# One fused layer on eight cores: how expert rows, biases and weight loads reach their places

### What is the reference?

```python
xn = layernorm(x)                                  # x: (4, 4096, 1024)
q, k = rope(rmsnorm(xn @ Wq.T + bq)), rope(rmsnorm(xn @ Wk.T + bk))   # 16 heads of 64
v = xn @ Wv.T + bv
pattern = square(q @ k.T / 64) * causal            # no softmax
s = xn + (pattern @ v) @ Wo.T
# 8 experts, the best 2 of each token, softmax over those two
gate = softmax(top2(xn @ gate_w.T + gate_b))
g = silu(sum_e gate[e] * (xn @ expert_w[e] + expert_b[e]))
out = x + s * g
```

### What was edited?

- The expert weights and Wv lie in DRAM in four slices each, and are loaded with one slice per packet: 512 float32 became 128 times the number of rows held, so 2 KB or 4 KB where it was up to 16 KB. The keys and values of a group of 512 queries lie in DRAM by group first, and are loaded in packets of 4 KB where they were up to 16 KB.
- The biases are no longer in the early groups and no longer stored. Each expert tile is stored with a plain DMA, rows in slot order. Late in the attention (24 half rows in groups 206 to 224, eight more between the output pieces) the bias row is copied from PSUM into `y1` in SBUF, and two indirect DMAs gather the token's two expert rows from DRAM and add them onto it.
- The loads of z and x for the output are issued from GpSimd's queue where they were on SyncE's. The expert pieces start at group 64, the output pieces at 222; the weight blocks are issued every third group where it was every fourth.
- In the first 128 steps the cost model may give a diagonal step to ScalarE, which squares it whole, and GpSimd multiplies the mask into its first 128 columns in SBUF.

```diff
-B_FROM, B_TO = 1, 56
-CH_FROM, CH_TO = 66, 204
-O_FROM, O_TO = 226, 316
+CH_FROM, CH_TO = 64, 204
+B_FROM, B_TO = 206, 224
+O_FROM, O_TO = 222, 316
...
-    wv_d = dt("wv", [2, 128, KI * 512], F32, kind="ExternalInput")
+    wv_d = dt("wv", [2, 4, 128, KI * 128], F32, kind="ExternalInput")
...
-    we_d = dt("we", [2 * KI, 128, NE * 512], F32, kind="ExternalInput")
+    we_d = dt("we", [2 * KI, 4, 128, NE * 128], F32, kind="ExternalInput")
...
-    kv_d = dt("kvsp", [C2, 128, NQG, 4, 512], BF16)
+    kv_d = dt("kvsp", [NQG, C2, 128, 4, 512], BF16)
...
-    y_d = dt("ysum", [SO + 128, D], F32)
+    y_d = dt("yslots", [NTILE * 128, D], F32)
...
+    for rc in range(ROWS_IN):
+        chunks += [("O", rc, 0), ("O", rc, 1)]
+        if rc >= 4 and rc + 8 < RCO:
+            chunks += [("B", rc + 8, 0), ("B", rc + 8, 1)]
...
-                    if mask or by_v < by_a:
+                    masked = max(pool, by_a + 0.1) + 0.8
+                    if mask and i < 2 * CH_FROM and masked < by_v + 0.4:
+                        who.append("P")
+                        act, pool = by_a, masked
+                        freed["S", i], ready[i] = by_a + 0.1, masked + 0.1
+                    elif mask or by_v < by_a:
...
-        def store_bias(E, c):
-            rc, half = chunks[c][1:]
-            wait_chunk(E, c)
-            E.dma_start(out=y_d[rc * 128:(rc + 1) * 128,
-                                half * 512:(half + 1) * 512],
-                        in_=bias_row(c)).then_inc(s_yb[c % 4], 16)
...
+        def store_rows(E, k):
+            for half in range(2):
+                wait_chunk(E, chunk_no["H", k, half])
+            E.dma_start(out=y_d[k * 128:(k + 1) * 128, :], in_=yst[k % 2]
+                        ).then_inc(s_yo[k % 2], 16)
...
+        def pool_mask(E, i):
+            off, mask, who = steps[i][3:6]
+            if who == "P":
+                E.wait_ge(s_mk, 16)
+                E.wait_ge(s_act, int(n_act[i]))
+                P = both_heads(pat[i % NPAT], off)[:, :, 0:128]
+                E.tensor_tensor(
+                    P, P, masks[:, :].rearrange("p q -> p () q").broadcast_to(
+                        [128, 2, 128]), ALU.mult).then_inc(s_pm, 1)
...
-            E.indirect_dma_start(
-                out=y_d[:, :],
-                out_offset=bass.IndirectOffsetOnAxis(
-                    ap=sidx[:, 2 * k:2 * k + 1], axis=0),
-                in_=yst[k % 2], in_offset=None, compute_op=ALU.add
-            ).then_inc(s_yo, 16)
...
+            E.indirect_dma_start(
+                out=y1[rc], out_offset=None, in_=y_d[:, :],
+                in_offset=bass.IndirectOffsetOnAxis(
+                    ap=idx[:, i:i + 1], axis=0),
+                compute_op=ALU.add).then_inc(s[rc % 4], 16)
...
-            cast_at = {2 + 4 * i: j for i, j in enumerate(
+            cast_at = {2 + 3 * i: j for i, j in enumerate(
...
+                    for w in range(C2):
+                        load_z(E, w)
+                    for i in range(2):
+                        E.wait_ge(s_yo[i], 16 * ((NTILE + 1 - i) // 2))
+                    for rc in range(4):
+                        gather_sum(E, rc, False)
+                    for rc in range(4):
+                        load_xc(E, rc)
+                    gather_sum(E, 0, True)
+                    gather_sum(E, 1, True)
             pool_rest(E, 0)
-            pool_rest(E, 1)
             for rc in range(ROWS_IN):
+                gather_sum(E, rc + 4, False)
+                gather_sum(E, rc + 2, True)
+                pool_rest(E, rc + 1)
                 pool_final(E, rc)
-                pool_rest(E, rc + 2)
```

More of the change, by code:

```diff
@@ L143, in kv_after @@
                    default=None)
-    chunks = [("B", rc, half) for rc in range(RCO) for half in range(2)]
-    NBIAS = len(chunks)
-    chunks.append(("T", 0, 0))
+    chunks = [("T", 0, 0)]
     for k in range(NTILE):
@@ L153, in build_program @@
     NLAST = len(chunks)
-    chunks += [("O", rc, half) for rc in range(ROWS_IN) for half in range(2)]
+    chunks += [("B", rc, half) for rc in range(ROWS_IN) for half in range(2)]
+    NBIAS = len(chunks)
+    for rc in range(ROWS_IN):
+        chunks += [("O", rc, 0), ("O", rc, 1)]
+        if rc >= 4 and rc + 8 < RCO:
+            chunks += [("B", rc + 8, 0), ("B", rc + 8, 1)]
     NCH = len(chunks)
+    biases = [ch[1:] for ch in chunks if ch[0] == "B"]
     chunk_no = {ch: c for c, ch in enumerate(chunks)}
@@ L168, in build_program @@
     NP = len(pieces)
-    stage = [{"B": 0, "T": 1, "H": 1, "O": 2}[chunks[p[0]][0]]
-             for p in pieces]
-    windows = [(B_FROM, B_TO), (CH_FROM, CH_TO), (O_FROM, O_TO)]
+    stage = [(p[0] >= NLAST) + (p[0] >= NBIAS) for p in pieces]
+    windows = [(CH_FROM, CH_TO), (B_FROM, B_TO), (O_FROM, O_TO)]
     def plan():
-        pe = act = dve = 0.0
+        pe = act = dve = pool = 0.0
         ready, freed, av_end, z_end = {}, {}, {}, {}
@@ L308, in build_program @@
     z_at = {n: b for b, n in z_of.items()}
-    first_y = group_of[NLAST - 1] + 4
+    first_y = group_of[NLAST - 1] + 1
     NZ = (NQG - 1) * C2
-    assert first_y < z_at[NZ] and group_of[NLAST] > first_y + 8
+    assert first_y < z_at[NZ] and group_of[NLAST] >= first_y
     silu_at = {}
@@ L317, in build_program @@
         silu_at.setdefault(group_of[chunk_no[("O", rc, 0)]], []).append(rc + 2)
-    silu_at.setdefault(group_of[NLAST] - 4, []).insert(0, 0)
-    silu_at.setdefault(group_of[NLAST] - 3, []).insert(0, 1)
+    for rc in range(2):
+        silu_at.setdefault(group_of[NBIAS] - 1, []).insert(rc, rc)
     silu_at.setdefault(group_of[NCH - 1] + 1, []).extend(
@@ L325, in build_program @@
                               len(chunk_at) - 1), []).append(rc)
-    n_act = np.cumsum([s[5] == "A" for s in steps])
-    n_cpy = np.cumsum([0 if s[5] == "A" else 1 + (s[4] and s[3] < 384)
+    n_act = np.cumsum([s[5] != "V" for s in steps])
+    n_cpy = np.cumsum([0 if s[5] != "V" else 1 + (s[4] and s[3] < 384)
                        for s in steps])
+    n_masked = np.cumsum([s[5] == "P" for s in steps])
     n_own_sq = np.cumsum([s[5] == "V" for s in steps])
@@ L486, in build_program @@
             sem(n) for n in ("scores", "act_sq", "dve_cp", "dve_sq", "av"))
-        s_zc = sem("z_copied")
+        s_zc, s_pm = sem("z_copied"), sem("masked")
         s_zout = [sem(f"z_stored{i}") for i in range(2)]
@@ L492, in build_program @@
         s_mb, s_mo = sem("bias_tile"), sem("o_half")
-        s_yb = [sem(f"bias_stored{i}") for i in range(4)]
+        s_g1 = [sem(f"ld_first{i}") for i in range(4)]
+        s_g2 = [sem(f"ld_second{i}") for i in range(4)]
         s_ca, s_cv = sem("chunk_out_act"), sem("chunk_out_dve")
-        s_yo = sem("y_added")
-        s_yg = [sem(f"ld_y{i}") for i in range(4)]
-        s_xc = [sem(f"ld_xc{i}") for i in range(4)]
+        s_yo = [sem(f"y_stored{i}") for i in range(2)]
+        s_xc = [sem(f"ld_xc{i}") for i in range(8)]
         s_zr = sem("ld_z")
@@ L541, in load_kv @@
             E.dma_start(
-                out=kv[n][:, kv_base[n]:kv_base[n] + 2048 * (qg + 1)],
-                in_=kv_d[w, :, 0:qg + 1].rearrange("p g c r -> p (g c r)")
+                out=kv[n][:, kv_base[n]:kv_base[n] + 2048 * (qg + 1)]
+                .rearrange("p (g c) -> p g c", g=qg + 1),
+                in_=kv_d[0:qg + 1, w].rearrange("g p c r -> p g (c r)")
             ).then_inc(s_kv[n % C2], 16)
@@ L576, in store_z @@
                         in_=zst[n % 2]).then_inc(s_zout[n % 2], 16)
-        def bias_row(c):
-            rc, half = chunks[c][1:]
-            return yst[rc % 2][:, half * 512:(half + 1) * 512]
-        def store_bias(E, c):
-            rc, half = chunks[c][1:]
-            wait_chunk(E, c)
-            E.dma_start(out=y_d[rc * 128:(rc + 1) * 128,
-                                half * 512:(half + 1) * 512],
-                        in_=bias_row(c)).then_inc(s_yb[c % 4], 16)
[L589 to L593, removed]
+        def store_rows(E, k):
[3 more added lines that the diff above has]
+                        ).then_inc(s_yo[k % 2], 16)
         def z_place(E, n):
@@ L609, in wait_pat_free, with wait_row_free @@
                 E.wait_ge(s_vm, 2 * RC)
[L611 to L614, removed]
+        def wait_row_free(E, k):
+            if k >= 2:
+                E.wait_ge(s_yo[k % 2], 16 * (k // 2))
+            elif k == 0:
                 E.wait_ge(s_vout[2], 16 * (RC // 2 // 3))
@@ L617, in wait_bias_free, with wait_sum_free, y1_half @@
                 E.wait_ge(s_vm, 2 * RC)
[L619 to L624, removed]
+        def wait_sum_free(E, rc):
+            if rc >= 12:
+                E.wait_ge(s_fin, rc - 11)
+            else:
+                E.wait_ge(s_mh, 2 * NTILE)
+        def y1_half(rc, half):
+            return y1[rc][:, half * 512:(half + 1) * 512]
         def wait_chunk(E, c):
@@ L637, in wait_bank @@
                 wait_chunk(E, i)
-            elif steps[i][5] == "A":
+            elif steps[i][5] != "V":
```

(98 more changed lines are left out.)

### What did one profiled run look like?

How to read it: one execution, slowest core, us unless ns; L and a number is a source line. 1 busy time by engine, 2 the same in 40 slices (tenths; PEclk the granted TensorE clock), 3 DMA queues, 4 the chain that set the end, 5 groups by cost and what they waited for, 6 DMA issues and landing times.

```text
span 1202.2 us, 20904 instructions; the slowest of 8 cores (1191.0 to 1202.2 us)
## 1 busy us (share of the span) xinstructions
PE 963.0 (80%) x5784; PEld 350.3 (29%) x5784; DVE 706.9 (59%) x1077; ACT 641.7 (53%) x791; POOL 480.3 (40%) x368
## 2 busy tenths in 40 slices
PE   1839999999969744566999899899899717998885
PEld 1314444444434311111233233233232202222222
DVE  2547989899844624345755344444344617678884
ACT  3344654644533123345665566576666817777680
POOL 2324655645689500000032232333232106556666
PEclk9969999999999855557899899899999959999998
DMA  9964562627636999999457677676676995553322
GB/s 190 219 190 108 174 191 82 201 71 193 159 73 121 149 214 222 239 211 227 139 104 168 137 147 166 136 166 150 146 173 141 154 329 208 180 162 141 141 97 79
DMA packets 90553, 195.23 MB, mean 162 GB/s; under 512 B 15096, under 2 KB 51064, under 8 KB 85072
## 3 DMA queue, kind: packets, MB, share of 16 engines
q1 hardware_dynamic: 73504, 137.22, 38.5%
q0 software_dynamic: 16656, 55.91, 27.6%
q10 hardware_dynamic: 288, 0.79, 0.2%
HBM read 152.73 MB, written 66.40 MB: 182 GB/s over the span
## 4 chain that ended last, share of the span: by engine, by line
PE 40%; DMA 28%; DVE 8%; issue 8%; SPq 6%; ACT 5%; POOL 3%; DVEq 0%; ACTq 0%; POOLq 0%
PE ps L815 9%; DMA ysum<-s_sb,s_sidx 9%; PE ps L927 8%; PE ps L944 6%; DMA ysum<-s_early,s_sidx 6%; PE ps L861 6%; PE ps L997 5%; DMA kvsp<-s_sb 5%; DMA ysum<-s_sb 4%; PE ps L960 4%; ACT s_sb L1182 3%; DVE s_sb L1510 2%; DMA s_sb<-kvsp 2%; DVE s_we L1310 2%; DMA ysum<-s_early 1%
## 5 line engine op out<-in xcount | busy, mean ns | idle before, releaser
L1182 ACT ACTIVATE s_sb<-ps 128x1024 bf16<-128x1024 f32 (+3 forms) x442 | 394.6, 932 | 212.3 <-PE ps L927 209.7
L927 PE MATMUL ps<-s_sb 64*128 64x512 bf16 (+3 forms) x1248 | 204.5, 384 | 118.8 <-DVE s_sb L1527 41.8
L944 PE MATMUL ps<-s_sb 128*64 128x512 bf16 (+3 forms) x1248 | 192.7, 393 | 5.6 <-DVE s_sb L1512 1.9
L815 PE MATMUL ps<-s_we 128*128 128x512 bf16 x768 | 177.4, 386 | 8.0 <-DVE s_sb L1356 6.4
L997 PE MATMUL ps<-s_we,s_sb 128*128 x624 | 173.9, 391 | 3.5 <-issue 1.2
L1512 DVE TENSOR_TENSOR s_sb<-s_sb 128x1024 bf16<-128x1024 bf16 (+3 forms) x198 | 140.6, 710 | 21.0 <-DVE s_sb L1507 0.5
L927 PEld LDWEIGHTS ps<-s_sb 64*128 64x128 bf16 x1248 | 52.3, 95 | 271.4 <-issue 267.7
L1510 DVE CAST s_sb<-ps 128x1024 bf16<-128x1024 f32 x70 | 85.4, 1221 | 77.9 <-PE ps L927 77.2
L861 PE MATMUL ps<-s_we 128*128 128x512 bf16 x512 | 124.2, 400 | 6.6 <-DVE s_we L1310 6.6
L1726 POOL TENSOR_TENSOR s_sb<-s_we 128x512 bf16<-128x512 f32 x64 | 80.3, 1276 | 77.4 <-DVE s_we L1310 77.0
L1310 DVE SCALAR_TENSOR_TENSOR s_we<-ps,s_bkT,s_we 128x512 f32<-128x512 f32 x128 | 87.5, 743 | 37.0 <-ACT s_sb L1153 27.2
(11 more groups left out here) (128 smaller groups left out, 1004.1 us busy)
## 6 DMA issues: line engine op xcount, KB each, us to landing
s_we<-x SPq DMA_DIRECT2D x48, 512.0 KB, 10.7
s_we<-we POOLq DMA_DIRECT2D x16, 1024.0 KB, 14.4
s_sb<-kvsp SPq DMA_DIRECT2D x8, 2048.0 KB, 10.1
s_sb<-kvsp SPq DMA_DIRECT2D x8, 1536.0 KB, 10.5
s_we<-rope SPq DMA_DIRECT2D x8, 1024.0 KB, 10.9
kvsp<-s_sb SPq DMA_DIRECT2D x32, 256.0 KB
kvsp<-s_sb SPq DMA_DIRECT2D x16, 512.0 KB, 4.9
s_sb<-kvsp SPq DMA_DIRECT2D x8, 1024.0 KB, 15.3
```

What stands on the lines that cost most here:

```text
L815: mm = E.matmul(ptri[n % 3][:, eo * 512:(eo + 1) * 512], w[c // 4][:, c % 4 * D + ki * 128: c % 4 * D + ki * 128 + 128], xnT[g % 2][:, ki ...
L927: mm = E.matmul(bank(slot[i][0] + u)[:, off:512], kv[n][64 * u:64 * u + 64, at:at + 128], qT[n % 4][64 * u:64 * u + 64, off:512], start=Tr ...
L944: mm = E.matmul(pz[64 * u:64 * u + 64, off:512], kv[n][:, at + u * 64:at + u * 64 + 64], pat[i % NPAT][:, u * 512 + off:(u + 1) * 512], st ...
L1182: E.activation(both_heads(pat[i % NPAT], off), pair(i, off), AF.Square).then_inc(s_act, 1)
```

### How long did it take before?

| | |
|---|---|
| time, median of 3 runs (lowest to highest) | 1198.87 us (1197.73 to 1201.01) |
| the profiled execution: its time, its span | 1203.78 us, 1202.2 us |
| spans of the eight cores | 1191.0 to 1202.2 us |
| busy: PE, DVE, ACT, POOL | 80%, 59%, 53%, 40% |
| PE busy and granted clock, 60 to 360 us | 256.96 of 300 us, 0.93 |
| PE busy and granted clock, 420 to 450 us | 12.03 of 30 us, 0.50 |
| PE busy and granted clock, 480 to 510 us | 15.44 of 30 us, 0.50 |
| PE busy and granted clock, 600 to 660 us | 59.32 of 60 us, 1.00 |
| PE busy and granted clock, 840 to 960 us | 106.33 of 120 us, 0.97 |
| PE busy and granted clock, 960 to 990 us | 4.71 of 30 us, 0.59 |
| PE busy and granted clock, 1050 to 1110 us | 53.26 of 60 us, 1.00 |
| a full step: ACT square; DVE copy | 932 ns mean; 1221 ns mean |
| a bias half row's copy: ACT; DVE | 587 ns; 691 ns |
| DMA, mean over the span | 162 GB/s, 195.23 MB in 90553 packets |

### Faster or slower?

Slower: a run takes 5.5% more time than it did.

The changed kernel takes 1265.65 us (median, 1263.08 to 1269.27) against 1199.94 us of the kernel before (1197.73 to 1201.75): a ratio of 1.0551, with a 95% interval of 1.0518 to 1.0584. All eight cores are slower (spans 1246.0 to 1263.7 us, before 1191.0 to 1202.2 us). Times here are medians of the runs in which all cores kept their clock; in one run each of the second and fourth experiments (1353.56 and 1301.33 us) some cores of one die did not, and these two are not counted. The traces divide the time as follows.

What follows compares the result with a forecast made beforehand. It took full DMA engines as the early limit, a TensorE wait for keys and values as the late one, TensorE between; 38 + 18 - 9 - 3, 44 to 49 us with projections' stores, gave 1152 us (1115 to 1182).

Steps and rivals of the forecast that it cites:

- The step that failed: At the program's end, the last rows' two gathers and silu come later than the read back sums did: about 3 us lost.
- The strongest way to the other side: Output rows: late gathers cost 3 us more for each of 16 rows, early gain lost: about 1215 us; chance of slower 0.06.
- The early stretch: From 398 to 600 us, before the expert pieces: bias stores leave the full DMA engines, 35 to 40 us gained.
- the stores that wait: Before the expert pieces: smaller packets should give waiting stores a larger part of the DMA engines; no separate size.
- GpSimd's masks: Early diagonal steps: GpSimd's masking and the quicker squares matter only if the engines bind; no size given.
- The expert stretch: Between the two ends TensorE is nearly always busy, so storing tiles in place of adding them gives nothing.
- Keys and values: At the later end TensorE waits 24.1 us behind loads of z, x and sums; on another queue, some 18 us gained.
- The bias copies: 32 copies at 0.59 or 0.69 us move to a stretch bound by ScalarE and VectorE: 8 to 10 us lost.

Runs made afterwards that it cites:

- second and fourth experiments: Second: changed kernel with loads of z and x back on SyncE's queue, 1267.82 us; fourth: changed kernel with all diagonal steps on VectorE again, 1271.03 us.

### Why was the prediction wrong?

The forecast was 1152 us, faster by about 4%; measured were 1265.65 us, slower by 5.5%. The main cause of the outcome is one order of instructions among the output rows. Each row needs two gathers, the second of which adds onto the first, and then ScalarE's silu. GpSimd issues the second gather of a row only after the final addition of the row three earlier, ScalarE is to take the silu half a row later, and the gather needs 9.4 us. So ScalarE stood idle for 126.3 us in all before the 16 silus, with the attention's squares behind them. With the second gather issued one row earlier, and nothing else changed, the idle time was 19.7 us and the kernel took 1174.09 us.

**The step that failed** said that the last rows' two gathers and silu come later than the sums read back did, about 3 us at the end. It looked only at the end of the program, and put the wait in every row before that at nothing. A row takes about 18 us where nothing waits for a gather, so half a row is 9 us. Of that GpSimd's addition (2.35 us), the first gather's own time on GpSimd (1.6 us) and the gaps take 4.4 us before the second gather is issued. Less than 5 us were left for a transfer of 9.4 us; in one round of the trace ScalarE was ready for the silu 3.3 us after that issue, and waited 6.57 us more. What was missing came back in each row, at first on ScalarE, then on TensorE, then on the addition that lets the next gather go. Moving the gather gave 91.6 us, 7.6 us for each of the 12 rows that are finished in the loop. The strongest way to the other side that the prediction named came near this: gathers slower than the output pieces need, 3 us more for each of 16 rows, and the early gain lost. But the cause was not their speed, as they landed in 9.7 us where the kernel was fast; and its own terms, 48 us and 38 us on top of 1152 us, add up to about 1238 us and not to its 1215 us.

**The early stretch** was forecast to gain 35 to 40 us, from bias stores taken out of full DMA engines. The first expert tile came 39.8 us earlier (594.2 to 554.4 us). The size was worked out from the bytes of the bias stores alone, so that it fits is in part luck: with the weights in large packets again the tile started at 573.4 us, so about half of the gain was the packets. The other half goes with the bias stores leaving; but weight blocks issued more densely and keys and values laid out in smaller packets changed with it, and no run parts these three. The prediction also had the packets shorten the stores that wait. The long store of values did not get shorter than before (44.40 us against 31.13 us), and the two such stores on the chain took 62.3 us with small packets and 66.7 us with large ones; what got clearly shorter were the waits for the stores of z. The Trainium skill ("DMA: Bandwidth & Descriptors", section "Queues, rings and completion order") says that each DMA engine takes turns between the queues packet by packet, and drains a whole packet (a group of descriptors, and so not what the profile counts as a packet) before it switches. The z stores fit that, with TensorE waiting 34.1 us for their copies beside small packets and 54.4 us beside large ones; the stores of values hardly show it.

**GpSimd's masks** were forecast to matter only if the engines bind. With VectorE masking all diagonal steps again the ratio to the kernel before was 1.0512, with GpSimd's masks 1.0551, and the intervals overlap. So they did not matter.

**The expert stretch** was forecast to gain nothing from storing tiles in place of adding them. It went from 340.9 to 322.5 us. Before, TensorE waited there about 12 us for copies of expert tiles (6.9, 3.4 and 0.3 us for VectorE's, 1.5 us for ScalarE's), which need a row buffer that the chain of additions in DRAM gives free. That chain held 52% of the path that ended last in that stretch. The clock was 0.94 to 1.00 before and 1.00 after. So "nothing" was wrong by 18.4 us. Both differences go with the additions leaving; no run put them back alone, and that they are the cause is not shown.

**Keys and values** were forecast to overtake the other loads, for 18 us. The wait of 24.1 us did vanish. But the gathers took its place: the first row's two needed 29.9 and 21.6 us among 14.41 MB of loads. With z and x on SyncE's queue again these gathers landed sooner, TensorE waited 17.2 us for keys and values, and the kernel took 1267.82 us. So of that term nothing is seen in the time of the changed kernel.

**The bias copies** were forecast at 9 us. No run measures them alone. With the gather moved, the stretch of the output rows is still 26.5 us longer than before (293.6 to 267.1 us), where the forecast had it about 6 us shorter, and the kernel is 22 us above the forecast. The start of the rows, the copies and GpSimd's 32 gathers of 1.6 us are the candidates; how they share it stays open.

### What carries over to other kernels?

When a value that was loaded far ahead is replaced by a chain on an in-order queue (issue, gather, then a use on another engine), ask of each row, not of the last one, which instruction the issue stands behind and how long after it the use stands in its own engine's order. That distance has to be longer than the transfer, or the loop runs at the transfer's pace, and all that stands behind the use in its engine waits too. A prefetch of the first of two dependent gathers does not help when the second is issued late. And where the DMA engines are full, as they were here, moving loads between queues may decide only who waits.

### What did the runs show of the hardware?

- A gather with addition of 128 rows of 4 KB from DRAM into SBUF took GpSimd 1.6 us and landed 9.4 us (median, 6.3 to 31.1) after its issue; plain stores of the same size, from SBUF to DRAM on SyncE's queue, landed in 3.0 to 3.1 us (medians).
- Waiting cost more than its own time, as the clock fell with it. In the stretch from 938 to 1170 us the granted clock was 0.77 in the changed kernel and 0.88 with the gathers a row earlier, and from 927 to 938 us, with no matmul at all, it was 0.50, the lower level of 1.2 GHz:

```profile
927.00:938.00 11.00, 0.00 (x0) 0.00 (x0) 0.00 (x0) 0.00 (x0) 0.00 (x0) 0.50 1.01 282
938.00:950.00 12.00, 3.00 (x9) 0.60 (x9) 0.69 (x1) 4.24 (x4) 8.79 (x5) 0.50 0.17 27
```

  The columns are the stretch and its length, busy time and instructions of PE, PEld, DVE, ACT and POOL, then the clock, the DMA share and GB/s. The 248 matmuls of the output projection after 938 us last 441 ns on average in the changed kernel, and 414 ns in the faster run. The Trainium skill ("TensorE: Matmul & The Clock Gate", section "What's actually happening") says that "the default state is throttled, and activity releases the throttle". The traces agree as far as these stretches go: 0.50 with no matmul at all, and 1.00 from 1100 to 1112 us of the changed kernel, with matmuls in 10.49 of 12 us.
